# Grouped-query attention: rotation read from PSUM, the reciprocal root applied by GpSimd, the maxima added by VectorE

## The diff under test

VectorE multiplies the projection, still in PSUM, by the norm weight and the cosine or sine table, without waiting for the reciprocal root; GpSimd adds the two products and then multiplies by the root. The matmul with ones runs once per batch, into two PSUM banks that ScalarE copies to SBUF; VectorE adds that to each score block on its way from PSUM to one of three probability buffers, where ScalarE takes Exp in place. Two value blocks stay among the units, three behind them, seven are in the trial phase, and two stand behind the maxima. The layer norm and the angles of later batches are spread over the score blocks.

```diff
-    VALUES_BY_UNIT = {0: 0, 4: 1, 8: 2, 12: 3, 16: 4}
-    VALUES_BETWEEN = (5, 6, 7, 8)
-    VALUES_BY_TRIAL = {14: 9, 18: 10, 22: 11, 30: 12, 31: 13}
+    VALUES_BY_UNIT = {0: 0, 9: 1}
+    VALUES_BETWEEN = (2, 3, 4)
+    VALUES_BY_TRIAL = {3: 5, 7: 6, 11: 7, 15: 8, 19: 9, 23: 10, 27: 11}
+    VALUES_LAST = (12, 13)
+    STEPS = PAIRS * len(COLS)
+    SLOTS = 3
+    ANGLE_AFTER = {2: 1, 4: 2, 5: 3, 7: 4, 10: 5, 12: 6}
...
+        def value_bank(j):
+            if j in VALUES_LAST:
+                return [pv_ps[:, 2, :], misc_ps[:, :]][VALUES_LAST.index(j)]
+            return pv_ps[:, j % 2, :]
...
-                        g.wait_ge(normed_done.sem, normed_done.at(b, n + 1))
-                        if n >= 2:
-                            g.wait_ge(rope_done.sem, rope_done.at(b, n - 1))
-                        g.tensor_tensor(view(by_cos[:, n % 2, :]), view(normed[:, n % 2, :]), table(cos), ALU.mult).then_inc(by_cos_done.sem, 1)
+                        g.wait_ge(by_cos_done.sem, by_cos_done.at(b, n + 1))
                         g.wait_ge(by_sin_done.sem, by_sin_done.at(b, n + 1))
-                        g.wait_ge(by_cos_done.sem, by_cos_done.at(b, n + 1))
-                        g.tensor_tensor(exact, view(by_cos[:, n % 2, :]), view(by_sin[:, n % 2, :]), ALU.add).then_inc(rope_done.sem, 1)
+                        g.tensor_tensor(by_cos[:, n % 2, 0:width], by_cos[:, n % 2, 0:width], by_sin[:, n % 2, 0:width],
+                                        ALU.add).then_inc(summed.sem, 1)
+                        g.wait_ge(summed.sem, summed.at(b, n + 1))
+                        g.wait_ge(rstd_done.sem, rstd_done.at(b, n + 1))
+                        g.tensor_tensor(exact, view(by_cos[:, n % 2, :]), view(rstd[:, n % 2, :]), ALU.mult).then_inc(rope_done.sem, 1)
...
+                    a.wait_ge(peaks_spread.sem, peaks_spread.at(b))
+                    a.copy(peak_rows[:, :, :], pv_ps[:, 0:2, :]).then_inc(peak_rows_done.sem, 1)
+                    copy_values(VALUES_LAST[0])
                     for j, (lo, n) in enumerate(KEYS):
-                        a.wait_ge(score_done.sem, score_done.at(b, j + 1))
-                        if j >= 2:
-                            a.wait_ge(pv_done.sem, pv_done.at(b, j - 1))
-                        both = 2 * (j % 2)
-                        a.activation(prob[0:n, j % 2, :, :],
-                                                  big_ps[0:n, both:both + 2, :].rearrange("p c (i k) -> p (c i) k", i=4),
-                                                  ACT.Exp).then_inc(prob_done.sem, 1)
-                        if j == 3:
+                        a.wait_ge(shifted.sem, shifted.at(b, 2 * j + 2))
+                        now = prob[0:n, j % SLOTS, :, :]
+                        a.activation(now, now, ACT.Exp).then_inc(prob_done.sem, 1)
+                        if j == 0:
+                            copy_values(VALUES_LAST[1])
+                        if j == 4:
                             N.scalar(a, b + 1)
...
                     if n >= 3:
-                        pe.wait_ge(normed_done.sem, normed_done.at(b, n - 2))
+                        pe.wait_ge(by_sin_done.sem, by_sin_done.at(b, n - 2))
...
                     def scores(j):
                         lo, n = KEYS[j]
-                        if j >= 2:
-                            pe.wait_ge(prob_done.sem, prob_done.at(b, j - 1))
                         for half in range(2):
+                            if j < 2:
+                                pe.wait_ge(peak_done.sem, peak_done.at(b, STEPS - 3 + 2 * j + half))
+                            else:
+                                pe.wait_ge(shifted.sem, shifted.at(b, 2 * (j - 2) + half + 1))
                             bank = big_ps[0:n, 2 * (j % 2) + half, :]
                             for g in (2 * half, 2 * half + 1):
-                                pe.matmul(bank[:, g % 2 * 256:g % 2 * 256 + 256], k_sb[:, g, lo:lo + n],
-                                          q_sb[:, 4 * g:4 * g + 4, :], start=(g % 2 == 0), stop=False,
-                                          skip_group_check=True)
-                            if j == 0:
-                                pe.wait_ge(peak_block_done.sem, peak_block_done.at(b, half + 1))
-                            mm = pe.matmul(bank, key_ones[:, 0:n], peak_block[:, 4 * half:4 * half + 4, :],
-                                           start=False, stop=True, skip_group_check=True)
-                        mm.then_inc(score_done.sem, 1)
+                                mm = pe.matmul(bank[:, g % 2 * 256:g % 2 * 256 + 256], k_sb[:, g, lo:lo + n],
+                                               q_sb[:, 4 * g:4 * g + 4, :], start=(g % 2 == 0), stop=(g % 2 == 1),
+                                               skip_group_check=True)
+                            mm.then_inc(score_done.sem, 1)
 
                     def weigh(j):
                         lo, n = KEYS[j]
                         pe.wait_ge(prob_done.sem, prob_done.at(b, j + 1))
+                        if j == 0:
+                            pe.wait_ge(v_copied.sem, v_copied.at(b, len(KEYS) - 1))
+                        if j == VALUES_LAST[1]:
+                            pe.wait_ge(v_copied.sem, v_copied.at(b, len(KEYS)))
                         for i in range(PAIRS):
-                            mm = pe.matmul(pv_ps[:, i // 3, i % 3 * 129:i % 3 * 129 + 129], prob[0:n, j % 2, i, :],
+                            mm = pe.matmul(pv_ps[:, i // 3, i % 3 * 129:i % 3 * 129 + 129], prob[0:n, j % SLOTS, i, :],
                                            v_sb[0:n, j, i // 2, :], start=(j == 0 and i % 3 == 0),
                                            stop=(j == len(KEYS) - 1), skip_group_check=True)
                         mm.then_inc(pv_done.sem, 1)
 
                     scores(0)
+                    pe.wait_ge(neg_peak_done.sem, neg_peak_done.at(b))
+                    pe.transpose(misc_ps[:, 0:P], neg_peak[:, :], K.ident[:, :]).then_inc(peak_turned.sem, 1)
+                    scores(1)
+                    pe.wait_ge(v_copied.sem, v_copied.at(b, VALUES_LAST[0]))
+                    for half in range(2):
+                        pe.wait_ge(peak_block_done.sem, peak_block_done.at(b, half + 1))
+                        mm = pe.matmul(pv_ps[:, half, :], key_ones[:, :], peak_block[:, 4 * half:4 * half + 4, :],
+                                       start=True, stop=True)
+                    mm.then_inc(peaks_spread.sem, 1)
+                    for j in VALUES_LAST:
+                        values(j)
                     for j in range(len(KEYS)):
-                        if j + 1 < len(KEYS):
-                            scores(j + 1)
+                        if j + 2 < len(KEYS):
+                            scores(j + 2)
                         weigh(j)
-                        if j == 6:
+                        if j == 7:
+                            pe.wait_ge(v_copied.sem, v_copied.at(b, len(KEYS)))
                             N.tensor(pe, b + 1, K.ident)
...
-                        v.wait_ge(rstd_done.sem, rstd_done.at(b, n + 1))
-                        if n >= 2:
-                            v.wait_ge(by_cos_done.sem, by_cos_done.at(b, n - 1))
-                        now = normed[:, n % 2, :]
-                        v.scalar_tensor_tensor(now[:, 0:width], big_ps[:, n % 3, 0:width],
-                                                              norm_w[:, which:which + 1], rstd[:, n % 2, 0:width],
-                                                              ALU.mult, ALU.mult).then_inc(normed_done.sem, 1)
-                        v.wait_ge(normed_done.sem, normed_done.at(b, n + 1))
+                        v.wait_ge(square_done.sem, square_done.at(b, n + 1))
                         if n >= 2:
                             v.wait_ge(rope_done.sem, rope_done.at(b, n - 1))
-
+                        raw = view(big_ps[:, n % 3, :])
+                        v.scalar_tensor_tensor(view(by_cos[:, n % 2, :]), raw, norm_w[:, which:which + 1], table(cos),
+                                               ALU.mult, ALU.mult).then_inc(by_cos_done.sem, 1)
                         for half in range(2):
                             src = slice(half * HALF, (half + 1) * HALF)
                             dst = slice((1 - half) * HALF, (2 - half) * HALF)
-                            last = v.tensor_tensor(view(by_sin[:, n % 2, :])[dst], view(now)[src], table(sin[src, :]),
-                                                   ALU.mult)
+                            last = v.scalar_tensor_tensor(view(by_sin[:, n % 2, :])[dst], raw[src], norm_w[src, which:which + 1],
+                                                          table(sin[src, :]), ALU.mult, ALU.mult)
                         last.then_inc(by_sin_done.sem, 1)
...
-                    normalise(b + 1)
-                    v.wait_ge(table_done.sem, table_done.at(b + 1, 3))
-                    for k in range(1, 7):
```

(67 more changed lines are left out.)

## The computation

```python
q = (draft_hidden @ Wq.T).reshape(bsz, draft_len, H, HD)
q = _rms_norm(q, q_norm_w).transpose(0, 2, 1, 3)
kv_in = jnp.concatenate([context_hidden, draft_hidden], axis=1)
k = (kv_in @ Wk.T).reshape(bsz, total_len, KVH, HD)
v = (kv_in @ Wv.T).reshape(bsz, total_len, KVH, HD).transpose(0, 2, 1, 3)
k = _rms_norm(k, k_norm_w).transpose(0, 2, 1, 3)
q = _rope(q, draft_position_ids)          # x * cos + rotate_half(x) * sin
k = _rope(k, full_position_ids)
k = jnp.repeat(k, N_REP, axis=1)
v = jnp.repeat(v, N_REP, axis=1)
scores = jnp.einsum('bhqd,bhkd->bhqk', q, k) * SCALE
probs = jax.nn.softmax(scores, axis=-1)
attn = jnp.einsum('bhqk,bhkd->bhqd', probs, v)
return attn.transpose(0, 2, 1, 3).reshape(bsz, draft_len, H * HD) @ Wo.T
```

## The kernel as it stood

| | before |
|---|---|
| time, median of 3 runs | 2412.31 us (2411.7 to 2412.51) |
| profiled execution: its own time, its span | 2413.09 us, 2411.4 us |
| busy, whole program: PE / DVE / ACT / POOL | 1980.4 / 1276.7 / 964.5 / 651.5 us |
| one batch of the attention, from trial to trial: time, PE busy | 150.18 us, 141.49 us |
| four value blocks in a row behind the units (PE x16, timeline) | 7.03 us |
| granted TensorE clock, mean | 0.915 |
| sine products (DVE, x288) | 293.5 us, 1019 ns each |
| normalised tile (DVE, x144) | 94.8 us, 658 ns each |
| cosine product, sum for keys (POOL, x144, x128) | 193.1 us, 159.0 us; 1341, 1242 ns each |
| Exp of the scores (ACT, x112) | 114.7 us, 1024 ns each |
| value projection (PE, x448, four to a block) | 214.4 us, 610 ns each |

### One profiled run, no edit

How to read it: one execution, slowest core, us unless ns; L and a number is a source line. 1 busy time by engine, 2 the same in 40 slices (tenths; PEclk the granted TensorE clock), 3 DMA queues, 4 the chain that set the end, 5 groups by cost and what they waited for, 6 DMA issues and landing times. The chain is left out here.

```text
span 2411.4 us, 37856 instructions
## 1 busy us (share of the span) xinstructions
PE 1980.4 (82%) x13732; PEld 1261.9 (52%) x13732; DVE 1276.7 (53%) x2397; ACT 964.5 (40%) x1546; POOL 651.5 (27%) x527
## 2 busy tenths in 40 slices
PE   5887878887587748699999999999999999895656
PEld 2554545555355533248465474654746547463434
DVE  7554664553244424771845728457284572842642
ACT  3653545653233313442534425344253442531222
POOL 6221333221233320340703407033070330700110
PEclk9998998998688879799999999999999999997666
DMA  4666564557200022100000000000000000001000
GB/s 125 149 163 156 136 146 101 149 128 180 80 7 7 4 85 93 46 27 2 17 27 17 27 0 17 27 17 27 1 16 27 17 27 4 12 0 57 10 18 20
DMA packets 78463, 130.85 MB, mean 54 GB/s; under 512 B 11537, under 2 KB 70685, under 8 KB 77598
## 3 DMA queue, kind: packets, MB, share of 16 engines
q1 hardware_dynamic: 75198, 122.59, 19.2%
q10 hardware_dynamic: 3168, 6.88, 0.8%
HBM read 106.63 MB, written 22.82 MB: 54 GB/s over the span
## 5 line engine op out<-in xcount | busy, mean ns | idle before, releaser
L1149 POOL TENSOR_TENSOR gqa_by_cos<-gqa_normed,gqa_cos 128x416 f32<-128x416 f32 (+1 forms) x144 | 193.1, 1341 | 692.5 <-DVE gqa_normed L1399 692.5
L1409 DVE TENSOR_TENSOR gqa_by_sin<-gqa_normed,gqa_sin 64x416 f32<-64x416 f32 (+2 forms) x288 | 293.5, 1019 | 6.9
L1241 PE MATMUL gqa_big_ps<-gqa_weights_ctxT,gqa_weights_wk 128*128 128x416 f32 (+1 forms) x520 | 217.1, 541 | 42.7 <-DVE gqa_normed L1399 31.6
L1215 ACT ACTIVATE gqa_prob<-gqa_big_ps 128x1024 f32<-128x1024 f32 x112 | 114.7, 1024 | 306.0 <-PE gqa_big_ps L1307 306.0
L1302 PE MATMUL gqa_big_ps<-gqa_q,gqa_k 128*128 128x256 f32 (+1 forms) x896 | 230.9, 380 | 0.0
L1315 PEld LDWEIGHTS gqa_pv_ps<-gqa_v,gqa_prob 128*128 128x128 f32 (+1 forms) x1792 | 216.4, 191 | 18.3 <-issue 3.5
L1315 PE MATMUL gqa_pv_ps<-gqa_v,gqa_prob 128*128 128x129 f32 (+1 forms) x1792 | 219.3, 275 | 0.0
L1270 PE MATMUL gqa_pv_ps<-gqa_weights_wv,gqa_weights_ctxT 128*128 128x512 f32 x448 | 214.4, 610 | 0.0
L1152 POOL TENSOR_TENSOR gqa_k<-gqa_by_cos,gqa_by_sin 128x416 f32<-128x416 f32 (+1 forms) x128 | 159.0, 1242 | 67.4 <-DVE gqa_by_sin L1409 67.4
L1302 PEld LDWEIGHTS gqa_big_ps<-gqa_q,gqa_k 128*128 128x128 f32 (+1 forms) x896 | 155.9, 183 | 33.7
L1241 PEld LDWEIGHTS gqa_big_ps<-gqa_weights_ctxT,gqa_weights_wk 128*128 128x128 f32 x520 | 92.8, 193 | 148.2 <-DVE gqa_normed L1399 73.7
(11 more groups left out here) (379 smaller groups left out, 3473.1 us busy)
## 6 DMA issues: line engine op xcount, KB each, us to landing
cross_k_stack<-cross_k_spread SPq DMA_DIRECT2D x32, 672.0 KB, 10.5
cross_k_stack<-cross_k_spread SPq DMA_DIRECT2D x32, 528.8 KB, 8.4
gqa_weights_ctxT<-in_ctxT SPq DMA_DIRECT2D x7, 1601.0 KB, 6.4
cross_k_spread<-cross_k_parts SPq DMA_DIRECT2D x24, 448.0 KB, 12.7
cross_k_spread<-cross_k_parts SPq DMA_DIRECT2D x24, 352.5 KB, 2.7
gqa_pos<-in_pos SPq DMA_DIRECT2D x10, 800.5 KB, 4.1
gated_weights_wqk<-in_ctxT SPq DMA_DIRECT2D x4, 1601.0 KB, 8.7
cross_ctxT<-in_ctxT SPq DMA_DIRECT2D x4, 1601.0 KB, 16.7
```

The lines of the kernel that those rows point to most:

```text
L1149: g.tensor_tensor(view(by_cos[:, n % 2, :]), view(normed[:, n % 2, :]), table(cos), ALU.mult).then_inc(by_cos_done.sem, 1)
L1215: a.activation(prob[0:n, j % 2, :, :], big_ps[0:n, both:both + 2, :].rearrange("p c (i k) -> p (c i) k", i=4), ACT.Exp).then_inc(prob_done ...
L1241: mm = pe.matmul(big_ps[:, n % 3, 0:hi - lo], wk[:, m, g * D:(g + 1) * D], ctxT[:, m, lo:hi], start=(m == 0), stop=(m == CH - 1))
L1409: last = v.tensor_tensor(view(by_sin[:, n % 2, :])[dst], view(now)[src], table(sin[src, :]), ALU.mult)
```

## A guess before measuring

TensorE was taken to nearly bound the batch, with VectorE setting the pace in the key projection. Units 9 to 11 us and score stage 2 us were counted as 11.5 us a batch, 92 us in all: 2320 us, between 2296 and 2356.

## On the chip

The edit saved 4.2% of the run time.

The changed kernel takes 2310.64 us (median of 4 runs, 2306.03 to 2320.27) against 2412.41 us before (4 runs, 2411.7 to 2413.5): a ratio of 0.9579, 95% interval 0.9559 to 0.9599, 102 us less. The profiled execution took 2310.09 us, its span is 2308.3 us.

The account below looks back on a forecast made before the run.

Parts of the forecast that it names:

- VectorE sets the pace of the units, and its products from PSUM take 0.65 us: Key projection: VectorE, busy 38.96 of 42.15 us, falls from 3.1 to 2.4 us a unit, with three products of 0.65 us.
- The bound passes to GpSimd at 2.7 us a unit, and TensorE needs about the same: Units: GpSimd's two operations, 1.26 and 1.34 us, with gaps about 2.7 us; TensorE similar, since four value blocks, 7.03 us, leave.
- The prediction's way to a slower kernel: Units: VectorE without pause slows GpSimd's operations to 1.9 us each, 3.8 us a unit; 2445 us; chance of slower 0.05.
- The units end 9 to 11 us earlier: Over 18 units, the stretch ends some 9 to 11 us earlier in each batch.
- In the maxima two more value blocks fill slack: Of the value blocks taken from the units, two more go into the maxima and fill slack there.
- A further 2 us from the score stage: Score stage, 56.58 us: loses 28 ones-matmuls, 6 us, gains two; VectorE's additions, about 0.75 us each, hide beneath TensorE.
- the 3.5 us charged for them: Behind the maxima: the two value blocks placed there were said to cost 3.5 us.

Follow-up runs that it names:

- The score part alone: Kernel before, with only maxima spread once and added by VectorE, three buffers, layer norm and angles spread over the blocks; 2390.82 us, ratio 0.9907.

## Looking back

### Why the prediction was right, and which terms were off

The time was forecast at 2320 us and came at 2310.64; of 92 us expected, 102 came. The main cause is the rotation, whose products wait neither for GpSimd nor for the reciprocal root any more: with it alone in the old kernel the units of a batch fell from 64.69 to 55.40 us and the time from 2411.28 to 2335.52 us, 76 us. The score part alone gave 20 us; and moving the value blocks gave nothing in the net, since with both parts and the old places the kernel took 2305.72 us.

- **"VectorE sets the pace of the units, and its products from PSUM take 0.65 us": right in size.** The sine products went from 1.02 to 0.66 us. Before, the second of each pair ended 0.44 to 0.55 us after GpSimd's cosine product, whether that took 1.26 or 1.60 us: it stood until GpSimd was through. Writing them as scalar_tensor_tensor, as the changed kernel does, but with both operands in SBUF changed nothing (2414.38 against 2416.89 us), and fed from a copy in SBUF, ahead of the root, they took 1.07 us each. The Trainium skill has a rule that fits, on its page "SBUF — State Buffer", in "Who interferes with whom": a VectorE instruction with two SBUF inputs contends with a GpSimd instruction that reads SBUF; one with at most one SBUF input, outside the modes in which VectorE uses two ports, does not. The trace agrees on VectorE's side: with one operand in PSUM the products of 416 columns keep 0.64 to 0.66 us while GpSimd runs through.
- **The missing term: the start ahead of the root.** The prediction counted VectorE's speed alone. With the products from PSUM but behind the root, as before, the kernel took 2445.84 us, 1.2% more than before: a PSUM bank is then held for three products, 1.97 us behind the root, where the old kernel held it for one, 0.65 us. And with the early start but sine products from SBUF the units took 61.3 us, not 55.4. Only both together bring 55.40 us, and there TensorE is the bound, busy for 55.37 of 55.41 us with nine value blocks in the stretch.
- **"The bound passes to GpSimd at 2.7 us a unit, and TensorE needs about the same": right in place, too long.** GpSimd's operations also became shorter, 1.23 and 1.07 us, and with the gaps a key unit takes 2.49 us. VectorE needs hardly less: its bf16 copy waits only 0.07 us for GpSimd's result. TensorE needs more than that with nine value blocks in the stretch, and waits for the two with five. The prediction's way to a slower kernel, GpSimd slowed to 1.9 us an operation, appears in no run.
- **"The units end 9 to 11 us earlier": 13.5 us.** From the prediction's own unit costs, 3.1 and 2.7 us, 18 units give 7.7 us; it does not say where the rest comes from. The rotation gave 9.3 us; the four value blocks that left, 7.0 us of TensorE, gave 4.2 us, because VectorE and GpSimd then keep the pace.
- **"In the maxima two more value blocks fill slack": wrong with the two PSUM banks that they have.** The trials, which find the maxima, grew from 18.50 to 22.60 us in the mean. A value block waits 3.12 us for ScalarE, which makes the angle tables for 7.5 us in one piece, and in five of eight batches TensorE then ran at half clock for 3.4 or 6.8 us. With four banks for the value blocks the trials took 17.89 us, against 17.53 us with two blocks fewer, and the kernel 2277.39 us: the slack was there, the free bank was not.
- **"A further 2 us from the score stage": 3.5 us** (58.31 to 54.81 us from the last trial to the last weighing). The 28 ones-matmuls were counted at 6 us, and the weighing stretch fell by 6.9 us, part of which moved ahead of it; VectorE's additions, 0.69 us each, left TensorE busy for 54.54 of the stage's 54.70 us. Of the two value blocks behind the maxima one had stood there before, and the other fills 1.92 us in which TensorE would wait for the first shifted scores; the 3.5 us charged for them was too much.

A batch was forecast 11.5 us shorter and became 12.5 us shorter: the units and the score stage gave 4 to 6 us more than counted, and the trials took 4.1 us that were not counted at all. The range held because the two nearly cancel, which is luck: without the loss in the trials, with four banks, the kernel took 2277.39 us, below the 2296 us at which the range began.

### What to carry to other kernels

When two engines share a stretch, look at what ends together: an operation that always ends the same time after another engine's, however long that one takes, is probably waiting for it and not working. Here an operand taken from PSUM freed it. Before reading PSUM more often, count from which event to which each bank is held, and move the late factor (here the reciprocal root) behind the reads. And a block of work moved into "slack" brings its buffers along: ask which engine empties them and what that engine does in that stretch.

### What was not expected of the hardware

GpSimd's own operations became faster when VectorE stopped reading two operands from SBUF beside them: the second of them, of the same shape (a sum before, a product after), took 1.24 us before and 1.07 us after, and the same product 1.30 us when the sine products were given two operands in SBUF again. What is left between the two engines in the changed kernel depends on who begins first: of the 96 key units of 416 columns, in 88 VectorE's bf16 copy, from SBUF to SBUF, began just before GpSimd's addition; the copy took 0.38 us and the addition 1.19 to 1.25 us. In the 8 in which the addition began first it took 1.06 to 1.07 us, and the copy 1.22 to 1.23 us.

The wait of 3.12 us was the same in all eight batches, yet TensorE's clock fell from 2.4 to 1.2 GHz behind it in five of them only. Before the change a wait of 2.34 us was followed by 6.8 us at half clock in all eight.

With four value banks the clock fell for 3.4 us in every batch at the start of the tail, behind a score stage in which TensorE was busy 54.65 of 54.80 us; it cost about 0.6 us a batch. The changed kernel did the same in two of its eight batches. The rows show no idle time that would explain it, and why it happens was not tried.
